# A two-layer decoder: SiLU of the first feed-forward layer through tanh, and four PSUM banks for its gate and up results

**Profile.** One profiled execution on the slowest core, in us unless ns is written; L12 is line 12 of the kernel. 1 busy time (PEld: TensorE's weight loads), 2 busy tenths in 40 slices (PEclk: granted clock), 3 DMA queues, 4 the chain that ended last, 5 costly groups with the idle time before them and its releaser, 6 DMA issues. The chain is left out here.

```text
span 1253.0 us, 16682 instructions
## 1 busy us (share of the span) xinstructions
PE 967.4 (77%) x4832; PEld 702.3 (56%) x4833; DVE 624.7 (50%) x1493; ACT 359.3 (29%) x745; POOL 265.6 (21%) x352
## 2 busy tenths in 40 slices
PE   7357788868998799999998996667775567989840
PEld 6224454446776677787777674344543455656530
DVE  5546767732333475555552354576774522222245
ACT  4214344432332322222221121333431102333300
POOL 7000001001111022211211023112321361111166
PEclk9669999988999899999999998789897688999975
DMA  7665522100000000000000900000000322222124
GB/s 260 186 190 145 158 76 63 40 1 13 11 9 2 1 1 1 1 1 1 0 1 10 377 25 0 0 1 1 1 1 16 157 97 80 87 81 87 63 80 126
DMA packets 43288, 76.73 MB, mean 61 GB/s; under 512 B 6880, under 2 KB 34400, under 8 KB 41824
## 3 DMA queue, kind: packets, MB, share of 16 engines
q1 hardware_dynamic: 37856, 61.34, 15.6%
q0 software_dynamic: 5376, 14.69, 3.5%
HBM read 50.71 MB, written 25.17 MB: 61 GB/s over the span
## 5 line engine op out<-in xcount | busy, mean ns | idle before, releaser
L1071 PE MATMUL ff_u<-XT,pack 128*128 128x256 f32 (+1 forms) x640 | 147.1, 383 | 17.4 <-DVE ff_hidden L1257 16.6
L1071 PEld LDWEIGHTS ff_u<-XT,pack 128*128 128x128 f32 x640 | 118.6, 190 | 42.2 <-DVE ff_hidden L1257 26.1
L214 POOL TENSOR_SCALAR n_spread<-n_moments 128x2 f32<-128x2 f32 x40 | 8.8, 219 | 506.8 <-DVE n_moments L188 506.8
L597 DVE TENSOR_REDUCE at_neg_max<-at_row 128x2 f32<-128x512 f32 x128 | 80.2, 682 | 52.6 <-PE at_row L465 51.4
L564 ACT ACTIVATE at_probs<-at_col 128x1024 f32<-128x1024 f32 x64 | 65.5, 1024 | 64.6 <-PE at_col L479 64.5
L1094 PE MATMUL ff_y<-pack,ff_hidden 128*128 128x256 f32 x368 | 81.1, 380 | 1.9 <-DVE ff_hidden L1264 1.9
L1130 ACT ACTIVATE ff_act<-ff_u 128x256 f32<-128x256 f32 (+1 forms) x80 | 33.9, 427 | 169.2 <-PE ff_u L1071 169.1
L465 PE MATMUL at_row<-ks,qs 96*128 96x256 bf16 x256 | 50.1, 301 | 40.8 <-PEq L311 18.8
L1094 PEld LDWEIGHTS ff_y<-pack,ff_hidden 128*128 128x128 f32 x368 | 69.2, 190 | 11.7 <-DVE ff_hidden L1264 2.7
L2203 PE MATMUL ex_u<-pack,ex_x_t 128*128 x192 | 70.3, 489 | 0.0
L1257 DVE TENSOR_TENSOR ff_hidden<-ff_act,ff_u 128x256 f32<-128x256 f32 x64 | 26.7, 418 | 75.9 <-ACT ff_act L1130 75.7
(11 more groups left out here) (290 smaller groups left out, 1970.1 us busy)
## 6 DMA issues: line engine op xcount, KB each, us to landing
pack<-in_pack SPq DMA_DIRECT2D x1, 6424.0 KB, 19.0
sorted_rows<-zeros SPq DMA_DIRECT2D x1, 6144.0 KB, 36.2
ex_rows<-sorted_rows SPq DMA_DIRECT2D x48, 128.0 KB, 2.1
expert_out<-ex_y_sb POOLq DMA_DIRECT2D x48, 128.0 KB, 2.1
pack<-in_pack SPq DMA_DIRECT2D x4, 1088.0 KB, 13.6
m_down<-in_pack SPq DMA_DIRECT2D x1, 4096.0 KB, 12.8
pack<-in_pack SPq DMA_DIRECT2D x3, 1024.0 KB, 10.5
parts_q<-ph_parts_q SPq DMA_DIRECT2D x8, 384.0 KB, 2.9
```

The source lines that it names most:

```text
L597: eng.tensor_reduce(neg_max[:, t, G * g + 2 * pair:G * g + 2 * pair + 2], bank_row[:, 2 * pair:2 * pair + 2, :], AX.X, ALU.max, negate=Tru ...
L1071: last = eng.matmul(bank_u[u % 2][:, w, :], weights[:, i, col:col + P], c.XT[:, bass.ds(i * B * S + S * b.n, S)], start=i == 0, stop=i == ...
```

**Old kernel.**

| | before |
|---|---|
| time, median of 3 runs | 1254.39 us (1253.92 to 1255.76) |
| span of the profiled execution | 1253.0 us |
| feed-forward units on TensorE (L1071), first to last start | 425.4 to 670.9 us |
| TensorE idle before units, until a product was done (L1257) | 16.6 us, 23 times |
| TensorE idle before the down projection, until a product was done (L1264) | 1.9 us |
| Silu (L1130), 128 x 256 | 64 times, 384 ns |
| product with the up half (L1257), 128 x 256 | 64 times, 418 ns |
| product with the routing weights (L1264), 128 x 512 | 16 times, 684 ns |
| table loads before Silu (L1130) and before Exp (L1109) | 9 and 8, 1283 ns each |
| VectorE idle until Silu was done (L1257) | 75.7 us, 26 times |
| busy in 517 to 547 us: PE, DVE, ACT, POOL | 27.62, 17.80, 9.00, 4.24 us of 30 |

**Computes.**

```python
def _L0_ffn_ref(hidden_states, W_q, keys, down_embed, up_embed, gate_w, up_w, down_w):
    ...
    queries = (hidden_states @ W_q).reshape(2, n, RETRIEVAL // 2)
    routing = jnp.einsum('tnd,tdk->tnk', queries, keys)
    scores2, idx2 = jax.lax.top_k(routing, TOP_K)
    ...
    scores, pk = jax.lax.top_k(all_scores, TOP_K)
    indices = jnp.take_along_axis(all_idx, pk, axis=-1)
    de = down_embed[indices]
    ue = up_embed[indices]
    x = hidden_states.reshape(n, h)
    ew = jnp.einsum('nh,nkh->nk', x, de)
    ew = jax.nn.silu(ew) * jax.nn.softmax(scores, axis=-1)
    experts_states = jnp.einsum('nk,nkh->nh', ew, ue).reshape(b, s, h)
    mlp = jax.nn.silu(x @ gate_w) * (x @ up_w) @ down_w
    return mlp.reshape(b, s, h) + experts_states
...
x = _layernorm(x + _L0_ffn_ref(x, ...), axis=-1)
```

**Modification.** Silu(g) * u is written as 0.5 * (tanh(g/2) + 1) * g * u. ScalarE computes tanh(g/2); VectorE computes (tanh + 1) * g in one instruction into a new tile `doubled`, then multiplies as before. The factor 0.5 moves into the residual addition of the norm behind this layer, which becomes a scalar_tensor_tensor. The gate and up results and ScalarE's results go round in four buffers instead of two, so unit u waits for the product of unit u - 4, not u - 2. VectorE's semaphore counts two a unit.

```diff
-            eng.tensor_tensor(self.sum[:, :, :], self.y, x, ALU.add).then_inc(self.dve_norm, chain.one())
+            if self.half:
+                eng.scalar_tensor_tensor(self.sum[:, :, :], self.y, 0.5, x, ALU.mult, ALU.add).then_inc(self.dve_norm, chain.one())
+            else:
+                eng.tensor_tensor(self.sum[:, :, :], self.y, x, ALU.add).then_inc(self.dve_norm, chain.one())
...
+RING = 4
...
-        bank_u = [c.psum(f"ff_u{p}", (P, 2, S)) for p in range(2)]
+        bank_u = [c.psum(f"ff_u{p}", (P, 2, S)) for p in range(RING)]
...
-        act = [c.sb(f"ff_act{p}", [P, 2, S]) for p in range(2)]
+        act = [c.sb(f"ff_act{p}", [P, 2, S]) for p in range(RING)]
+        doubled = [c.sb(f"ff_doubled{p}", [P, 2, S]) for p in range(2)]
...
+        def ring(b, u):
+
+            return (UNITS_F * b.par + u) % RING
+
+        def emptied(eng, b, u):
+
+            if u >= RING:
+                eng.wait_ge(dve_u, b.count(2 * UNITS_F, 2 * (u + 1 - RING)))
+            elif b.past(1):
+                eng.wait_ge(dve_u, b.back(1).count(2 * UNITS_F, 2 * (UNITS_F + u + 1 - RING)))
...
                     for u in range(UNITS_F):
 
-                        if u < 2:
-                            if b.past(1):
-                                eng.wait_ge(dve_u, b.back(1).count(UNITS_F, UNITS_F - 1 + u))
-                        else:
-                            eng.wait_ge(dve_u, b.count(UNITS_F, u - 1))
+                        emptied(eng, b, u)
...
-                                last = eng.matmul(bank_u[u % 2][:, w, :], weights[:, i, col:col + P],
+                                last = eng.matmul(bank_u[ring(b, u)][:, w, :], weights[:, i, col:col + P],
...
-                    if u < 2:
-                        if b.past(1):
-                            eng.wait_ge(dve_u, b.back(1).count(UNITS_F, UNITS_F - 1 + u))
-                    else:
-                        eng.wait_ge(dve_u, b.count(UNITS_F, u - 1))
+                    emptied(eng, b, u)
                     n = 1 if u < FB else 2
-                    eng.activation(act[u % 2][:, 0:n, :], bank_u[u % 2][:, 0:n, :], ACT.Silu).then_inc(act_u, 1)
+                    eng.activation(act[ring(b, u)][:, 0:n, :], bank_u[ring(b, u)][:, 0:n, :], ACT.Tanh, scale=0.5).then_inc(act_u, 1)
...
+                    n = 1 if u < FB else 2
+                    gate, turn = act[ring(b, u)][:, 0:n, :], ring(b, u) % 2
+                    if u > 1:
+                        eng.wait_ge(dve_u, b.count(2 * UNITS_F, 2 * (u - 1)))
+                    elif b.past(1):
+                        eng.wait_ge(dve_u, b.back(1).count(2 * UNITS_F, 2 * (UNITS_F - 1 + u)))
+                    eng.scalar_tensor_tensor(doubled[turn][:, 0:n, :], gate, 1.0, bank_u[ring(b, u)][:, 0:n, :],
+                                             ALU.add, ALU.mult).then_inc(dve_u, 1)
+                    eng.wait_ge(dve_u, b.count(2 * UNITS_F, 2 * u + 1))
                     if u < FB:
-                        eng.tensor_tensor(hidden[:, u, :], act[u % 2][:, 0, :], bank_u[u % 2][:, 1, :],
+                        eng.tensor_tensor(hidden[:, u, :], doubled[turn][:, 0, :], bank_u[ring(b, u)][:, 1, :],
                                           ALU.mult).then_inc(dve_u, 1)
                     else:
                         eng.wait_ge(pe_w, b.count(1, 1))
                         e = u - FB
                         dst, src = (x.rearrange("p w (i j) -> p w j i", j=2)
-                                    for x in (hidden[:, FB + 2 * e:FB + 2 * e + 2, :], act[u % 2][:, :, :]))
+                                    for x in (hidden[:, FB + 2 * e:FB + 2 * e + 2, :], doubled[turn][:, :, :]))
                         eng.tensor_tensor(dst, src, bank_w[e][:, :, :, :], ALU.mult).then_inc(dve_u, 1)
```

More of the change, by code:

```diff
@@ L146, with __init__ @@
     SCALED, KEPT, POOL_PER = 2, 3, 3
-    def __init__(self, c, name, y_bank, y_done, t_bank, residual=None):
+    def __init__(self, c, name, y_bank, y_done, t_bank, half=False, residual=None):
+        self.half = half
         self.c, self.residual = c, residual
@@ L1036, in feed_forward @@
         pe_y = c.sem("ff_pe_y")
-        norm = Norm(c, "n3", bank_y[:, :, :], lambda eng, b: eng.wait_ge(pe_y, b.count(1, 1)), bank_t)
+        norm = Norm(c, "n3", bank_y[:, :, :], lambda eng, b: eng.wait_ge(pe_y, b.count(1, 1)), bank_t, half=True)
         def ahead(b, u):
@@ L1049, in turn_weights @@
                     if b.past(1):
-                        eng.wait_ge(dve_u, b.back(1).count(UNITS_F, UNITS_F))
+                        eng.wait_ge(dve_u, b.back(1).count(2 * UNITS_F, 2 * (UNITS_F)))
                     for e in range(EB):
@@ L1082, in down_mlp @@
                     for k in range(FB):
-                        eng.wait_ge(dve_u, b.count(UNITS_F, k + 1))
+                        eng.wait_ge(dve_u, b.count(2 * UNITS_F, 2 * (k + 1)))
                         eng.matmul(bank_y[:, 0, :], hidden[:, k, 0:P], c.f_down[:, k, :], start=k == 0, stop=False)
@@ L1091, in down @@
                             if t == 0:
-                                eng.wait_ge(dve_u, b.count(UNITS_F, k + 1 if k < FB else FB + (k - FB) // 2 + 1))
+                                eng.wait_ge(dve_u, b.count(2 * UNITS_F, 2 * (k + 1 if k < FB else FB + (k - FB) // 2 + 1)))
                             weights = c.f_down[:, k, :] if k < FB else c.w_up_embed[:, k - FB, :]
```

**Outcome.** The edit hardly moved the run time (+0.3%).

The changed kernel takes 1257.45 us (median of 9 runs, 1256.65 to 1262.8) against 1254.27 us for the kernel before (9 runs): a ratio of 1.003, 95% interval 1.0018 to 1.0041. The profiled execution spans 1257.7 us, before 1253.0 us; it was the second longest of the changed kernel's nine runs (1259.38 us), so the two traces lie 4.7 us apart where the medians lie 3.2 us apart.

A forecast was written before the change was run, and what follows sets the result against it. VectorE's chain was taken to bound each round: 23.7 us plus 6.15, 2.0 and 0.4, given as 32.4 against 32.3. Six rounds add about 1 us, the first two perhaps 0.5: 1256 us, range 1246 to 1265.

The forecast's parts named there:

- The bank waits go.: TensorE in a steady round: four banks remove some 2.4 us of waits for ff_hidden to free one of two banks.
- Tanh and Exp share a table, so the 1.83 us pause on VectorE goes.: VectorE's 1.83 us pause for ScalarE's 1.28 us table load from Exp to Silu was expected to go.
- Each product costs 0.53 us more.: VectorE's second instruction: 0.48 us, about 0.53 with the wait; products 1 to 7 add 3.7 us, product 0's is hidden.
- The added instruction of product 8 hides behind a wait, that of product 9 does not: VectorE's wide products: product 8's addition vanishes in time ff_scaled waits out anyway; product 9's adds 0.8 us.
- Chain of 23.7 us, then 28 passes, the next unit and its activation, 32.4 us a round.: Steady round: VectorE's chain grows 2.7 to 23.7 us; behind it 6.15, 2.0 and 0.4 us; 32.4 us, was 32.3.
- The other side: VectorE's added instruction overlaps, costs 0.40 us; chain ends 1 us earlier in six rounds; about 1247 us; chance of faster 0.30.
- TensorE's own 29.9 us a round, if no wait were left.: TensorE's steady round of 32.3 us less some 2.4 us of bank waits, if nothing else bound it: 29.9 us.

**Why the prediction was right in its number, and wrong in where the time went.**

The forecast was 1256 us: the gain of the banks is eaten by the added VectorE instruction, and the feed-forward stage grows by about 1.5 us. Measured were 1257.45 us against 1254.27 us, a ratio of 1.003 (1.0018 to 1.0041). That the added instruction eats the gain was right; that the number came so close was in part luck, as the steps below show.

**The main cause that nothing was gained.** In each round TensorE computes ten units into PSUM banks, VectorE's product for a unit (product 0 to 9) frees its bank, and the down projection needs all ten products. Four banks take TensorE's waits for free banks away, and one more VectorE instruction for each product puts nearly as much waiting back at the end of the round. Measured per steady round of TensorE: 32.1 us before, 28.9 us with four banks alone (the kernel then takes 1243.7 us, ratio 0.991), 31.9 us with the change, and 28.9 us again when only the added instruction is taken out of the changed kernel (1236.8 us, ratio 0.985). So banks are worth 3.2 us a round and the instruction costs the round 3.0 us. In the changed kernel TensorE waits 13.5 us for the last products, where it waited 16.6 us for banks.

**The main cause that it is 0.3% slower.** It does not lie in the changed stage: with everything behind the feed-forward stage left out, the changed kernel takes 695.1 us and the kernel before 698.5 us. It lies in the unchanged stages behind, which took 569.2 us instead of 564.8 us in the traces. There, eight matmuls at 772 us take 3.78 instead of 1.99 us and four at 794 us 3.78 instead of 1.98 us, behind waits of the same length, at a granted clock of 0.50 instead of 1.00. With 0.6 us at the first matmuls of the next stage that is 4.2 of the 4.4 us.

That the change is not needed for this was shown by the kernel before with its next stage delayed by 2.1 us: it lost 4 to 8 us, and the same matmuls took 3.78 us. The kernel before varies in the same way by itself: in 26 later runs it took between 1251.91 and 1262.56 us, and the 18 runs whose mean granted clock was 0.910 or more have a median of 1255.39 us, the eight below it one of 1258.37 us. All nine runs of the changed kernel had 0.902 to 0.908. So, as far as these runs show, the 0.3% is a matter of how often and where the slow clock falls, and not a cost of the new instructions. Of the six profiles of whole kernels, only that of the kernel before has 564.8 us behind the stage; the others have 568.5 to 572.8 us.

What fixes where the slow stretches fall stays open: the changed kernel with its next stage delayed by 1.2 us, so that it began as late after the feed-forward stage's start as before, did not come back to the old time (ratio 1.0025, 1.0010 to 1.0041). The traces show that identical matmuls ran at either level of the granted clock, 1.00 or 0.50, and that this put 3.6 us on the two groups; what sets the level at a given moment, no run here shows.

Step by step:

- *The bank waits go.* Right: the waits before the units, 16.6 us in the stage, became 1.2 us.
- *Tanh and Exp share a table, so the 1.83 us pause on VectorE goes.* Right: Tanh starts at 536.72 us, within 0.1 us of the end of the last exponential's read, and the stage has no table load, where it had 17 of 1.28 us. That the two share a table was the author's expectation; what the trace shows is that the stage's 80 Tanh and 48 Exp activations take turns without a load between them.
- *Each product costs 0.53 us more.* This was the mis-sized term of the sum. The price came from an instruction of another stage, 0.48 us, that reads both tensors from SBUF and its scalar from a tensor. The added one reads one tensor from PSUM and has a constant for a scalar: 0.42 us, and from its start to the next instruction 0.45 us (526.63 to 527.08 us), so the wait between the two, put at 0.05 us, which was the author's estimate, is 0.03 us; the wide one of product 9 added 0.7 us, for 0.8. Seven at 0.45 us and 0.7 us, less the pause of 1.8 us, make 2.0 us; VectorE's chain, from its first product to the end of its last, grew by about 2.1 us, where 2.7 us were forecast. Which of the two differences makes the instruction 0.06 us shorter was not separated.
- *The added instruction of product 8 hides behind a wait, that of product 9 does not* (both are wide, with the routing weights). Right: the instruction ahead of product 9, which scales the routing weights (ff_scaled), ends with GpSimd's product in both kernels (547.34 and 547.32 us before, 548.46 and 548.43 us after), so it shrank from 1.64 to 1.12 us when its start moved back, while product 9 has 0.68 us of the added kind ahead of it.
- *Chain of 23.7 us, then 28 passes, the next unit and its activation, 32.4 us a round.* These terms (23.7, 6.15, 2.0 and 0.4 us) add up to 32.25 us and not 32.4, so even as forecast the rounds would not have grown beyond 32.3 us. The chain measured 23.2 us, and from its end (549.79 us) to the next one's start (558.50 us) it is 8.7 us: 31.9 us. So a steady round became 0.2 us shorter, not 0.1 us longer, and the stage 1.2 us shorter where 1.5 us longer was expected.
- *The other side: the instruction costs 0.40 us, the chain ends 1 us earlier in six rounds, 1247 us.* Six times 1 us taken from 1256 us make 1250 us, not 1247. Measured, the instruction costs 0.45 us and the chain ended 0.5 us earlier; that gain did not reach the kernel's time.
- *Nothing else moves.* This was not said but assumed, and it failed twice on the clock: one round's 28 passes took 8.00 instead of 6.31 us (granted clock 0.79 instead of 1.00), and the stages behind lost 4.4 us in the trace. The forecast came close by luck: its two errors, about 3 us too dear in the stage and 4.4 us too cheap behind it, work against each other.
- *TensorE's own 29.9 us a round, if no wait were left.* Too high by 1.0 us: with the waits really gone the round was 28.9 us. Of that, 0.2 us is the forecast's round of 32.3 us, which measured 32.1. The rest is that the 2.4 us of idle time shown between matmuls were not all that the waits cost: the rows of a round's 80 unit matmuls add up to 18.4 us before (7.07 + 3.72 + 1.99 + 1.89 + 3.72) and to 17.6 us with four banks alone (12.25 + 5.35), so breaking the run up costs 0.8 us beside the idle time.

**What to carry to other kernels.**

More buffers remove a wait only as long as the engine that empties them keeps up (here a round took 28.9 us without the added instruction and 31.9 us with it): add up the emptying engine's chain for one round, put the work that must follow its last product behind it, and compare that sum with the round as it is. Here that sum predicted the round to half a microsecond. The same sum without the added instruction (27.9 us, less than TensorE's own round) says that four banks should have been tried with the activation left alone, and so tried they gave 1243.7 us. When a change of a few microseconds comes out against the sum, cut the kernel behind the changed stage and time the cut: it tells a loss in the stage from one in untouched work behind it. And time the kernel before often enough to know its own spread: here that was 1251.9 to 1262.6 us, more than the difference in question.

**What the runs showed of the hardware.**

- A delay of 2.1 us ahead of unchanged stages cost 4 to 8 us in all. In its trace matmuls behind it fell into stretches of a lower granted clock: eight matmuls of 128 x 256 took 3.78 instead of 1.99 us, at 0.50 instead of 1.00.
- A table load of 1.28 us on ScalarE cost nothing in steady rounds with four banks (28.9 us with and without it), though with two banks a VectorE pause of 1.83 us ended only with the Silu behind such a load. From the end of the last exponential's read to the start of Silu the switch took 1.3 us (540.04 to 541.35 us).
- A scalar_tensor_tensor of 128 x 256 with one operand in PSUM took 0.42 us, as long as the tensor_tensor beside it.
